# Expert stage of an attention and mixture-of-experts layer: index lists by tile, one GpSimd loop, scatter issued ahead of gather

**Profiler page.** One profiled execution on the slowest core, in us unless ns is written; L12 is line 12 of the kernel. 1 busy time (PEld: TensorE's weight loads), 2 busy tenths in 40 slices (PEclk: granted clock), 3 DMA queues, 4 the chain that ended last, 5 costly groups with the idle time before them and its releaser, 6 DMA issues.

```text
span 736.8 us, 19657 instructions
## 1 busy us (share of the span) xinstructions
PE 700.3 (95%) x6664; PEld 653.4 (89%) x6665; DVE 481.0 (65%) x1071; ACT 413.7 (56%) x953; POOL 389.0 (53%) x408
## 2 busy tenths in 40 slices
PE   8989999999999967999999999999999999999991
PEld 7778888888888856999999999999999999999991
DVE  5789898898988856556557556555545555556551
ACT  4656667566676536546556556545545555546541
POOL 3063341433316523666666666666666666666663
PEclk9999999999999979999999999999999999999996
DMA  4412131211305232535435435335435434533332
GB/s 148 141 30 72 47 115 41 73 57 58 115 19 160 30 81 90 109 62 105 98 58 133 73 62 140 62 59 102 101 63 101 101 58 101 102 63 64 59 56 31
DMA packets 51867, 59.66 MB, mean 81 GB/s; under 512 B 9344, under 2 KB 48256, under 8 KB 51840
## 3 DMA queue, kind: packets, MB, share of 16 engines
q0 software_dynamic: 19776, 27.16, 22.9%
q1 hardware_dynamic: 32064, 32.16, 14.4%
HBM read 37.15 MB, written 22.15 MB: 80 GB/s over the span
## 4 chain that ended last, share of the span: by engine, by line
PE 36%; DMA 23%; issue 18%; POOL 11%; DVE 5%; POOLq 4%; ACT 2%; ACTq 0%; DVEq 0%
DMA out<-ybuf,s_idx 17%; PE A L1192 6%; PE A L1194 5%; DMA xg<-gather_table,g_idx 5%; PE A L1193 5%; POOL xg L485 5%; POOL out L501 4%; PE ring L1267 4%; PE ring L1240 3%; PE ring L1192 2%; PE ring L1193 2%; PE ring L1194 2%; POOL s_idx L497 1%; PE S L1240 1%; PE A L1284 1%
## 5 line engine op out<-in xcount | busy, mean ns | idle before, releaser
L501 POOL DMA_INDIRECT out<-ybuf,s_idx x98 | 161.8, 1651 | 62.1 <-POOL s_idx L497 46.3
L485 POOL DMA_INDIRECT xg<-gather_table,g_idx x100 | 102.2, 1022 | 93.7 <-issue 77.0
L1145 DVE TENSOR_TENSOR h_lo<-h,h_hi 128x256 fp32r<-128x256 f32 x196 | 83.6, 427 | 85.0 <-ACT h_hi L779 84.9
L779 ACT ACTIVATE h_hi<-h 128x256 fp32r<-128x256 f32 x196 | 81.9, 418 | 76.7 <-DVE h L1141 70.7
L1192 PE MATMUL ring<-w_hi,h_hi 128*128 128x256 f32 x392 | 113.8, 290 | 0.9 <-DVE h_lo L1145 0.7
L1192 PE MATMUL A<-gT_hi,w_hi 128*128 128x256 f32 x392 | 109.5, 279 | 1.5 <-issue 1.5
L1193 PE MATMUL ring<-w_lo,h_hi 128*128 128x256 f32 x392 | 109.1, 278 | 0.0
L1193 PE MATMUL A<-gT_lo,w_hi 128*128 128x256 f32 x392 | 109.1, 278 | 0.0
L1194 PE MATMUL ring<-w_hi,h_lo 128*128 128x256 f32 x392 | 109.1, 278 | 0.0
L1194 PE MATMUL A<-gT_hi,w_lo 128*128 128x256 f32 x392 | 109.1, 278 | 0.0
L1122 DVE TENSOR_SCALAR ybuf<-ring,w_tok 128x256 f32<-128x256 f32 x50 | 24.2, 484 | 85.2 <-DMA out<-ybuf,s_idx 73.5
(11 more groups left out here) (243 smaller groups left out, 2043.1 us busy)
## 6 DMA issues: line engine op xcount, KB each, us to landing
w_raw<-wffn SPq DMA_DIRECT2D x72, 192.0 KB
xa<-x SPq DMA_DIRECT2D x8, 512.0 KB, 4.6
gather_table<-xna SPq DMA_DIRECT2D x8, 512.0 KB, 3.2
xr<-x SPq DMA_DIRECT2D x8, 512.0 KB, 4.3
out<-yout SPq DMA_DIRECT2D x8, 512.0 KB, 3.3
out<-ybuf,s_idx POOLq DMA_INDIRECT x104, 3.9
xg<-gather_table,g_idx POOLq DMA_INDIRECT x100
w_raw<-wqk_nat SPq DMA_DIRECT2D x1, 512.0 KB, 5.2
```

The source lines that it names most:

```text
L485: pool.indirect_dma_start(out=xg[:, sub, :], out_offset=None, in_=table, in_offset=bass.IndirectOffsetOnAxis(ap=g_idx[:, sub:sub + 1], axi ...
L501: pool.indirect_dma_start(out=out, out_offset=bass.IndirectOffsetOnAxis(ap=s_idx[:, sub:sub + 1], axis=0), in_=ybuf[:, sub, :], in_offset= ...
L779: a.activation(h_hi[:, ic, :], h[:, ic, :], ACT.Copy).then_inc(hhi_ok, 1)
L1145: v.tensor_tensor(h_lo[:, ic, :], h[:, ic, :], h_hi[:, ic, :].bitcast(F32), ALU.subtract).then_inc(hlo_ok, 1)
```

**Timings so far.**

| | before |
|---|---|
| time, median of 3 runs | 737.84 us (737.15 to 739.43) |
| span of the profiled execution | 736.8 us |
| PE busy | 700.3 us (95%) |
| DVE busy | 481.0 us (65%) |
| ACT busy | 413.7 us (56%) |
| POOL busy | 389.0 us (53%) |
| tiles (h_lo written 196 times, 4 a tile) | 49 |
| time TensorE sat idle until a gather had landed | 10.9 us, 16 times |

**Task.**

```python
def _L0_ffn_ref(hidden_states, router_w, gate_w, up_w, down_w):
    ...
    probs = jax.nn.softmax(x @ router_w.T, axis=-1)
    w = _top_p_weights(probs, TOP_P)          # TOP_P = 0.9, other weights are zero
    for e in range(n_exp):                    # 8 experts, 512 inner features
        g = jax.nn.silu(x @ gate_w[e].T)
        u = x @ up_w[e].T
        y = g * u @ down_w[e].T
        out = out + y * w[:, e:e + 1]
...
xn = _layernorm(x, axis=-1)
x = x + _L0_attn_ref(xn, ...) + _L0_ffn_ref(xn, ...)
```

**Modification.** The list of expert e+1 is now laid directly behind the tiles of expert e in `idx_all` (VectorE copies it there, once per expert), so that tile t always has columns 2t and 2t+1. ScalarE copies the gather indices `g_idx`, VectorE the scatter indices `s_idx`. GpSimd reads the total number of tiles once and runs one loop over all tiles, in which the scatter of tile t stands ahead of the gather of tile t+2. Two of three scatters of zeros in the first stage are gone. The outputs wait for an earlier scatter than before.

```diff
-            add_zeros(0)
+            add_zeros()
             outputs_low(NBLK - 2, 0)
             outputs_low(NBLK - 2, 1)
-            add_zeros(1)
             add_residual(NBLK - 2, 0)
-            add_zeros(2)
             add_residual(NBLK - 2, 1)
...
-            def gather():
-
-                n = pool.snap(done)
+            def gather(n):
+
                 pool.wait_ge(xg_free, n + 1)
                 pool.wait_ge(wt_ok, n + 1)
                 pool.sem_inc(pool_gate, 1)
...
-            def scatter():
-
-                n = pool.snap(done)
-                pool.wait_ge(scattered_a, (n + 1) * DMA)
-                pool.wait_ge(scattered_b, (n + 1) * DMA)
+            def scatter(n):
+
+                pool.wait_ge(yd_ok, n + 2)
+                pool.wait_ge(ya_ok, n + 2)
                 pool.sem_inc(pool_gate, 1)
-                pool.wait_ge(yout_free, DMA * (NBLK + 1))
-                pool.sem_inc(pool_gate, 1)
-                link(g.tensor_copy(s_idx[:, :], idx_all[:, bass.ds(pool.snap(col2, min_val=0, max_val=NE * (NT // P) - SUB), SUB)]))
-                for sub, (scaled, landed) in enumerate(((ya_ok, scattered_a), (yd_ok, scattered_b))):
-                    pool.wait_ge(scaled, n)
-                    pool.sem_inc(pool_gate, 1)
+                for sub, landed in enumerate((scattered_a, scattered_b)):
                     pool.indirect_dma_start(
                         out=out, out_offset=bass.IndirectOffsetOnAxis(ap=s_idx[:, sub:sub + 1], axis=0),
                         in_=ybuf[:, sub, :], in_offset=None, compute_op=ALU.add).then_inc(landed, DMA)
...
-            def turn(e, j, first=False, gathering=True):
-
-                col = pool.snap(e * (NT // P) + j * SUB)
-                if gathering:
-                    gather()
-                    with pool.If(pool.snap(done) > LAG - 1):
-                        scatter()
-                    pool.sem_inc(pool_gate, 1)
...
-                pool.wait_ge(gathered, pool.snap(done) * (SUB * DMA))
-                pool.sem_inc(pool_gate, 1)
-                next_index(col + SUB)
...
+            n = pool.value_load(n_tiles[0:1, NE + 1:NE + 2], min_val=NE * MIN_TILES, max_val=NE * MAX_TILES)
+            total = pool.alloc_register("tiles_of_all")
+            pool.reg_mov(total, n)
+            gather(1)
+            pool.wait_ge(yout_free, DMA * (NBLK + 1))
+            with pool.Fori(0, pool.snap(total, min_val=NE * MIN_TILES, max_val=NE * MAX_TILES) - 1) as t:
+                scatter(t)
+                gather(t + 2)
+            scatter(pool.snap(total) - 1)
...
@@ ScalarE
                 a.activation(w_tok[:, bass.ds(n * (SUB * NE), SUB * NE)].rearrange("p (a e) -> p a e", a=SUB),
-                             xg[:, :, D:AUG], ACT.Copy).then_inc(wt_ok, 1)
+                             xg[:, :, D:AUG], ACT.Copy)
+                a.activation(g_idx[:, :], idx_all[:, bass.ds(n * SUB + SUB, SUB)], ACT.Copy).then_inc(wt_ok, 1)
...
                 act.wait_ge(y_ps, t * SUB + 1)
-                act.wait_ge(scattered_a, (t + 2) * DMA)
+                act.wait_ge(scattered_a, t * DMA)
                 act.wait_ge(wt_ok, t + 2)
...
@@ VectorE
                 dve.wait_ge(y_ps, t * SUB + 2)
-                dve.wait_ge(scattered_b, (t + 2) * DMA)
+                dve.wait_ge(scattered_a, t * DMA)
+                dve.wait_ge(scattered_b, t * DMA)
                 dve.wait_ge(wt_ok, t + 2)
+                c = dve.snap(scol, min_val=0, max_val=(NE * MAX_TILES - 1) * SUB)
+                v.tensor_copy(s_idx[:, :], idx_all[:, bass.ds(c, SUB)])
                 c = dve.snap(wcol, min_val=0, max_val=NE * MAX_TILES * SUB * NE - NE)
                 v.tensor_scalar(ybuf[:, 1, :], O[1][:, 0:D], w_tok[:, bass.ds(c + NE, 1)], None, ALU.mult).then_inc(yd_ok, 1)
...
+            def following_list(e, n):
+
+
+                dve.reg_mov(place, dve.snap(place) + n * SUB)
+                c = dve.snap(place, min_val=0, max_val=NE * (NT // P))
+                v.tensor_copy(idx_all[:, bass.ds(c, NT // P)], idx_lists[:, bass.ds((e + 1) * (NT // P), NT // P)])
...
```

More of the change, by code:

```diff
@@ L139, in build @@
         idx_acc = sb("idx_acc", [P, NE, 2, NT // P])
-        idx_all = sb("idx_all", [P, NE * (NT // P) + SUB], U32)
-        n_tiles = sb("n_tiles", [1, NE + 1], I32)
+        idx_all = sb("idx_all", [P, (NE + 1) * (NT // P) + SUB], U32)
+        n_tiles = sb("n_tiles", [1, NE + 2], I32)
         ybuf = sb("ybuf", [P, SUB, D])
@@ L206, in sb2 @@
             return ph2.enter_context(nc.sbuf_tensor(name, shape, dt))
-        idx_f = sb2("idx_f", [P, NE, NT // P])
+        idx_f = sb2("idx_f", [P, NE + 1, NT // P])
         cnt_i = sb2("cnt_i", [1, NE], I32)
@@ L373, in _ @@
             g.memset(idx_acc[:, :, :, :], 0.0)
-            g.memset(idx_all[:, NE * (NT // P):], 0)
+            g.memset(idx_all[:, :], 0)
             g.memset(vz[:, :, :, :, :], 0.0).then_inc(counts, 1)
@@ L395, in add_rows, with add_zeros @@
                         in_=ybuf[:, sub, :], in_offset=None, compute_op=ALU.add).then_inc(landed, DMA)
[L397 to L407, removed]
+            def add_zeros():
+                pool.wait_ge(yout_free, 2 * DMA)
+                g.iota(s_idx[:, :], pattern=[[P, SUB]], base=0, channel_multiplier=1).then_inc(pool_step, 1)
+                g.memset(ybuf[:, :, :], 0.0).then_inc(pool_step, 1)
+                pool.wait_ge(pool_step, 13)
                 add_rows()
@@ L503, in scatter @@
                         in_=ybuf[:, sub, :], in_offset=None, compute_op=ALU.add).then_inc(landed, DMA)
-            def turn(e, j, first=False, gathering=True):
-                col = pool.snap(e * (NT // P) + j * SUB)
-                if gathering:
-                    gather()
-                    with pool.If(pool.snap(done) > LAG - 1):
-                        scatter()
-                    pool.sem_inc(pool_gate, 1)
[L513 to L517, removed]
-                pool.wait_ge(gathered, pool.snap(done) * (SUB * DMA))
-                pool.sem_inc(pool_gate, 1)
-                next_index(col + SUB)
-            next_index(pool.snap(done))
-            gather()
+            pool.indirect_dma_start(
+                out=xg[:, 0, :], out_offset=None, in_=table,
+                in_offset=bass.IndirectOffsetOnAxis(ap=idx_all[:, 0:1], axis=0)).then_inc(gathered, DMA)
+            pool.indirect_dma_start(
+                out=xg[:, 1, :], out_offset=None, in_=table,
+                in_offset=bass.IndirectOffsetOnAxis(ap=idx_all[:, 1:2], axis=0)).then_inc(gathered, DMA)
             squares_low(NBLK - 1, 0)
@@ L526, in _ @@
             pool.wait_ge(count_ok, 1)
[L527 to L547, removed]
+            n = pool.value_load(n_tiles[0:1, NE + 1:NE + 2], min_val=NE * MIN_TILES, max_val=NE * MAX_TILES)
[7 more added lines that the diff above has]
+            scatter(pool.snap(total) - 1)
+            pool.wait_ge(scattered_a, (pool.snap(total) + 1) * DMA)
+            pool.wait_ge(scattered_b, (pool.snap(total) + 1) * DMA)
         @block.scalar
@@ L762, in tile @@
                 t = act.snap(done, min_val=0, max_val=NE * MAX_TILES - 1)
-                outputs_a(t)
+                if opening:
+                    act.sem_inc(ya_ok, 1)
+                else:
+                    outputs_a(t)
                 if quarter == 0 and not opening:
@@ L1038, in last_round @@
                 dve.wait_ge(idx_ok, s + 1)
-                chain.link(v.scalar_tensor_tensor(idx_f[:, :, :], idx_acc[:, :, 1, :], float(P), idx_acc[:, :, 0, :],
+                chain.link(v.scalar_tensor_tensor(idx_f[:, 0:NE, :], idx_acc[:, :, 1, :], float(P), idx_acc[:, :, 0, :],
                                                   ALU.mult, ALU.add))
-                v.tensor_copy(idx_all[:, 0:NE * (NT // P)], idx_f[:, :, :].rearrange("p e n -> p (e n)")).then_inc(tab_ok, 1)
+                v.memset(idx_f[:, NE, :], 0.0)
+                v.tensor_copy(idx_all[:, 0:NT // P], idx_f[:, 0, :]).then_inc(tab_ok, 1)
                 dve.wait_ge(table_in, DMA * NBLK)
@@ L1108, in _ @@
             dve.reg_mov(wcol, 0)
+            scol = dve.alloc_register("dve_scatter_col")
+            dve.reg_mov(scol, 0)
+            place = dve.alloc_register("dve_list_place")
+            dve.reg_mov(place, 0)
             def tokens_lo(n):
@@ L1133, in tile @@
                 t = dve.snap(done, min_val=0, max_val=NE * MAX_TILES - 1)
-                outputs_b(t)
+                if opening:
+                    dve.sem_inc(yd_ok, 1)
+                else:
+                    outputs_b(t)
                 splits = quarter is not None and not opening
@@ L1150, in tile @@
                 dve.reg_mov(wcol, t * (SUB * NE) + e)
+                dve.reg_mov(scol, t * SUB)
                 dve.reg_add(done, done, 1)
@@ L1158, in _ @@
             chain.link(v.tensor_scalar(n_tiles[:, 0:NE], cnt_i[:, :], MIN_TILES, None, ALU.max))
+            chain.link(v.tensor_copy(cum[0:1, 1, :], n_tiles[:, 0:NE]))
```

(8 more changed lines are left out.)

**Effect.** New time over old: 1.4171, so slower.

| | before | after |
|---|---|---|
| time, median of 4 runs each | 738.19 us | 1046.32 us (1044.23 to 1048.34) |
| ratio, 95% interval | 1 | 1.4171 (1.4140 to 1.4203) |
| span of the profiled execution | 736.8 us | 1044.7 us |
| PE busy | 700.3 us | 799.5 us |
| PE not busy (span less busy) | 36.5 us | 245.2 us |

The median before is of four runs here, the three of the table further up and one more. The span grew by 307.9 us: 208.7 us in which TensorE did nothing, and 99.2 us in which it was busy longer with the same 6664 matmuls and transposes.

The account below looks back on a forecast made before the run. A loop through scatter and gather, closed once per tile, was to bound the expert stage: 225 to 260 us added, less 10.9 us of existing waits, some 2 us of opening copies and a little tail, net about +227, giving 965 us (930 to 1010).

Parts of the forecast that it names:

- the ring: Expert stage: scatter(t) waits for tile t's scaled output, gather(t+2) follows it, TensorE needs it in tile t+1; about 225 to 260 us.
- 4.7 to 5.4 us late: Expert stage: tokens there at 374.9 to 375.6 against transposes at 370.18 before; this much more per tile, 48 of 49 tiles.
- the index copies and register steps taken from GpSimd: GpSimd, expert stage: near 3 us a tile, claimed off the path once GpSimd waits for TensorE's output.
- From VectorE's scaled half to the transposes: One expert-stage tile: scaled half ready at 365.9 with the index copy, gathered tokens there at 374.9 to 375.6.
- the first scatter started: GpSimd, each expert-stage tile: a scatter starts 0.70 us after its release, so at 366.6.
- the two took: GpSimd, each expert-stage tile: two scatters take 1.62 + 0.30 + 1.6 = 3.5 us, so until 370.1.
- the gather followed: GpSimd, each expert-stage tile: the gather starts 0.3 to 1.0 us behind the scatters, at 370.4 to 371.1.
- from its start to the transposes: Expert stage: 4.47 us pass from a gather's start to the TensorE transposes that wait for it.
- a net of 227 us: Whole kernel: added waits of 225 to 260 us, less existing gather waits, opening index copies and a little at the tail.
- The joint wait for both halves: Expert stage: scatter(t) waits until both output halves are scaled; the index copy ahead on VectorE adds about 0.2 us.
- The way to the other side: Expert stage: GpSimd's 8.7 us cycle sets the pace, gathers land in time, 10.9 us saved, about 727 us; faster given 0.02.
- The 10.9 us of waits: Expert stage: waits for gathers that exist already before the change, 10.9 us, taken off the forecast time.

**Why the prediction had the loop right and the loss too small.**

The main cause, shown, of the 1046.3 us against 738.2 us before: by issuing the scatter of tile t ahead of the gather of tile t+2, the change made TensorE's next tokens depend on its own last output. Output scaled, two scatters issued, two gathers issued and landed, transposed, down products, output: that loop (called the ring below, not to be taken for the tile `ring` of the profiles) is closed 48 times. With the gather put ahead again and everything else of the change kept, the kernel took 731.2 us instead of 1046.3 us; with only the two put the other way in the kernel before, it went from 739.0 us to 1002.6 us (one run). The wait in the ring also lowers TensorE's clock, which is worth 91.7 us of the loss.

Point by point:

- It was forecast that this ring sets the pace, that the gathered tokens come 4.7 to 5.4 us late in each of 48 tiles, and that the index copies and register steps taken from GpSimd are off the path. That held, with the lateness at the low end. From VectorE's scaled half to the transposes 9.0 to 9.7 us were forecast, and 9.09 us measured in one tile. In terms: the first scatter started 0.90 us after its release (forecast 0.70), the two took 3.66 us (3.5), the gather followed after 0.30 us (0.3 to 1.0), and from its start to the transposes went 4.22 us (4.47). TensorE waited 214.2 us for gathers in all, 4.5 us a tile, a little under the forecast. That the copies are off the path fits two runs with the scatter first and the halves released apart: with GpSimd making the copies (the kernel before, only the order changed) 1002.6 us, with the other engines making them 1002.4 us.
- It was forecast that the waits are all that is lost: a net of 227 us, and 965 us in the end. This is the step that failed. The sum let the down products behind the wait run at the pace of before. In the wait the granted clock fell from 1.00 to 0.50, and the first of the three kinds of down product then took 387 ns on average instead of 290 ns, the other two 362 and 357 ns instead of 278; TensorE's busy time grew by 99.2 us with the same instructions. And in this ring nothing hides it, since the next scatter waits for those very products. With the wait filled by 36 matmuls whose result is overwritten, the clock stayed at 1.00 and the kernel took 954.6 us, within the range that had been forecast; the 91.7 us between that and 1046.3 us are the clock's, 1.9 us a tile.
- The trace of before had the warning, at the seam between its two stages, where TensorE waited 2.7 us for VectorE and 2.9 us for the first gather. Its windows there (columns as above: from, to, length, busy us and count of PE, PEld, DVE, ACT, POOL, clock, DMA share, GB/s):

```profile
260.00:265.00 5.00, 1.57 (x36) 1.45 (x40) 4.38 (x9) 2.09 (x5) 1.45 (x2) 0.92 0.33 100
265.00:270.00 5.00, 2.08 (x19) 1.24 (x15) 2.36 (x2) 0.00 (x0) 3.31 (x3) 0.50 0.58 166
270.00:275.00 5.00, 5.00 (x72) 4.35 (x72) 1.36 (x7) 0.81 (x3) 0.00 (x0) 0.56 0.02 3
```

  TensorE was busy 3.65 us of the 10 from 260 to 270, the clock fell to 0.50, and it was still 0.56 in the 5 us after, in which TensorE was busy throughout. A forecast of 4.7 us or more of idle time in each tile should have been read against these rows.
- The Trainium skill has this case in the page "TensorE: Matmul & The Clock Gate", section "HAM oscillation — how this bites in real kernels": a matmul loop that waits some microseconds for a DMA in every turn gets its clock halved in each wait, and starts each turn cold. The trace agrees: 0.50 behind the waits of 4.5 to 4.7 us. The same section counts the loss as half of the time at the low clock. The matmuls after the wait were slow for about 5.1 us in one tile (563.75 to 568.8) and 2.9 us in the next (579.69 to 582.6), half of which is 2.5 and 1.5 us; the measured loss is 1.9 us a tile on average.
- The joint wait for both halves was in the forecast sum (0.2 us for the copy, and the scatter counted from VectorE's half), but not seen as a cost of its own. It is one: with the first half released by ScalarE alone and the index copy done before VectorE waits for the output, and the changed kernel otherwise as it was, it took 1002.4 us, 43.9 us less. The two were changed together, so their shares are open. In the tiles compared, the scatter starts 0.66 us earlier (0.87 us after ScalarE's half instead of 1.53 us), which is 32 us over 48 turns. The profiles have 34.5 us less of waiting for gathers (179.7 against 214.2 us) and 6.7 us less of TensorE's busy time (792.8 against 799.5 us), at a mean granted clock of 0.887 against 0.872.
- The way to the other side (GpSimd's own cycle of 8.7 us paces the stage and the gather lands in time, about 727 us) did not come true, but it bears on what the rest of the change is worth. With the gather first the kernel took 731.2 us against 739.0 us. The 10.9 us of waits that both this way and the forecast took off counted matmuls and their weight loads together; TensorE's transposes had waited 7.3 us for gathers, of which 1.9 us, for the first gather, were left. That error is a few us and is not what failed the forecast.

So the sum from 739.0 us, each term the difference of two runs: less 7.8 us for all of the change but the order, plus 223.4 us for the ring at full clock (954.6 less 731.2), plus 91.7 us for the clock, is 1046.3 us. The 44 us of the joint wait and the copy lie within the last two. Against 739.0 us the ring and the rest come to 215.6 us, where the forecast had 227: what it counted was near, and what it left out, the clock, made the miss.

**What to carry to other kernels.**

When two transfers share one issuing engine, ask of each what releases it, and issue first the one that is released earliest and needed soonest; here a gather that did not hang on the current tile's output was put behind a scatter that hung on the consumer's own output, and that closes a loop whose latency sets the length of every turn (13.40 us with the clock kept full, against 8.72 us from gather to gather where the gather stood first). Where a change makes TensorE wait several microseconds per turn (3.7 to 4.5 us on average in these kernels), price its next matmuls at the half clock as well. Keeping it busy in the wait takes that part off, but not the wait. A small delay in such a loop (0.66 us here) counts once per turn.

**What the runs showed of the hardware.**

- Work that is thrown away made the changed kernel faster: 1728 more matmuls, 91.7 us less, since they kept the granted clock at 1.00 through the wait. At 954.6 us it was still far behind the 739.0 us of the kernel before.
- The return to full clock was not at the same point of each tile: the 24 down products took 4.88 us in one tile (564.52 to 569.40) and 3.86 us in the next (580.45 to 584.31).
- The gathers took no longer behind the two scatters issued just ahead of them: from the gather's start to the transposes that waited for it passed 4.22 us in one tile and 4.16 us in the tile before it (559.59 to 563.75), against 4.47 us in a tile of the kernel before. In the first of these the second gather's instruction ended at 577.77 and the transposes began 1.92 us later. The Trainium skill, page "DMA: Bandwidth & Descriptors", section "Anatomy of one DMA — SWDGE (gpsimd) path", gives about 2.0 us as the fixed cost of a transfer issued by GpSimd, most of it completion. The 1.92 us are of that size, but they are counted from the end of the instruction and hold the movement of the data too, and how much of them is completion is not shown here.
